# Softmax normalisation of one attention stage moved to GpSimd, with new instruction orders

## What was changed

In stage `b` alone, GpSimd multiplies each half of the exponentials in place by the reciprocals of its sums (`pool_scale`, two operations on 128x512 elements for each pair), and TensorE's transposes wait for that. The spread of the reciprocals, its two transposes and VectorE's multiplication are gone there. `ORDER` and `BANK` are new for all engines; `WARM_UP` goes from 25 to 32 and `IDLE_WORK` from 70 to 68.

```diff
-WARM_UP = 25
-IDLE_WORK = 70
+WARM_UP = 32
+IDLE_WORK = 68
...
     "pe": (
-        "wwwwwwwwwwwwwwwwwwwwwwswnwskwknsqqnaskankkkdasaddkdnddadnddsdaddsaaddddqddqaadddkkkdddnanakbddbddbddddnaaddbbd"
+        "wwwwwwwwwwwwwwwwwwwwwwswwwknwsnkswwwwwwqqnasnaakkkskdkddadndddaaddsdnsddaaddddqddqaadddkkdkddnanadbkdbddbndddd"
...
-                    pe.wait_ge(T.s["exp"], T.at(i, "exp", r + 1))
+                    if T in (B,):
+                        pe.wait_ge(T.s["scaled"], T.at(i, "scaled", r + 1))
+                    else:
+                        pe.wait_ge(T.s["exp"], T.at(i, "exp", r + 1))
...
-            pe.wait_ge(T.s["wide"], T.at(i, "wide", KT))
-            for f in range(KT):
-                last = pe.transpose(ps[:, D + f * P:D + (f + 1) * P], T.wide[:, f, :], ident[:, :])
+            if not T in (B,):
+                pe.wait_ge(T.s["wide"], T.at(i, "wide", KT))
+                for f in range(KT):
+                    last = pe.transpose(ps[:, D + f * P:D + (f + 1) * P], T.wide[:, f, :], ident[:, :])
             filled(T, last, i, "o")
...
-            yield
-            dve.wait_ge(T.s["att"], T.at(i, "att", 1))
-            ps = wait_fill(T, dve, i, "o")
-            ins = dve.tensor_tensor(T.yT[:, :, :], T.yT[:, :, :], ps[:, D:2 * D].rearrange("p (f q) -> p f q", q=P), ALU.mult)
-            release(T, ins, i, "o")
+            if not T in (B,):
+                yield
+                dve.wait_ge(T.s["att"], T.at(i, "att", 1))
+                ps = wait_fill(T, dve, i, "o")
+                ins = dve.tensor_tensor(T.yT[:, :, :], T.yT[:, :, :], ps[:, D:2 * D].rearrange("p (f q) -> p f q", q=P), ALU.mult)
+                release(T, ins, i, "o")
...
+        def pool_scale(T, i):
+
+            pool = nc.gpsimd
+            for r in range(KT):
+                yield
+                pool.wait_ge(T.s["rec"], T.at(i, "rec", r + 1))
+                v = heads_of(T, r)
+                pool.tensor_tensor(v, v, bc(bc(T.rec[:, r, :], 2, S), 1, T.blocks), ALU.mult).then_inc(T.s["scaled"], 1)
```

More of the change, by code:

```diff
@@ L109 @@
     "sp": (
-        "nskessbnsssnsfsfbsksnnddendfbndnkbdsnnkeeknbfnbynydendkyndknebkfnydbefbennfkynkeddynfkeebyfnnkndbfnbfdynednbnf"
-        "kybynekynnfbfekefnebyddfkyyyy"),
+        "nkbsssbnssssfnssskndsnfbedndnkednnebknybfdnneefkfnenekydybbnbnekfkfdydnnkbynefnkbddnynenkfdykdffeybnbnednnkdfn"
+        "ybkyfnbennbeefbkydnfkfeydyyyy"),
     "pe": (
-        "wwwwwwwwwwwwwwwwwwwwwwswnwskwknsqqnaskankkkdasaddkdnddadnddsdaddsaaddddqddqaadddkkkdddnanakbddbddbddddnaaddbbd"
-        "dbaanbddekeeddeeddqddddaqddekeebenanaedbebaddkgkdggbggbdddaabncddbcnececcdddaadceedcddcdceqdqafddddfddfebeeenn"
@@ L115 @@
[L115 to L124, removed]
@@ L125 @@
-        "ghgbdhkchbccdbdcddcaabkhhcddcddcbddecaadefedfdfdeedddfddfddfkdkfkebekbeekbehkehhgbbgbgbgegeekeecwwwccchhceeeew"
-        "wwwwwwwwwecwwecwwwcwwgcgggfgfwwfwwwckcccfwwwwcfwwwfwwwwfcwwcwwwwcwhchkfwwwfwwfhhhffwwwwfwwwwfwwwwwwwwwwwhwwwhh"
-        "hh"),
-    "act": (
[L129 to L139, removed]
@@ L140 @@
-    "dve": (
[L141 to L161, removed]
@@ L162 @@
-    "pool": (
[L163 to L169, removed]
+        "wwwwwwwwwwwwwwwwwwwwwwswwwknwsnkswwwwwwqqnasnaakkkskdkddadndddaaddsdnsddaaddddqddqaadddkkdkddnanadbkdbddbndddd"
@@ new lines @@
+        "adadddbbabdndbaekeeddeeddqddddqaddekebeenanaedbebaddkgdkggndddggbbaabdcdbncecedccdddaadedecdcdcecdqqddfaddfdfd"
+        "eeeenanbefbfdefdkkfkaagkkgddgkhgngbdddkhhckhhcccbbacbdddnbaddeaacececdddcedeqddfddddfqfddeeeebnaanefbfefdkdkka"
+        "agfkgdggngdddbadhdcdkhndkcchccbkbabddcbkehecaaceddcddeheddqfddddfqfddeebeenanefafefbkfkkaagkkkggnddgghbdhkkhdc"
+        "hnhcbccbddcabddddbaddeaaddeecdcdececqqddfddddfdfdeeeebanenafefbaafgkgdfgkkggnhkkdhbddkhckkcccddcadbhdbddabddcn"
+        "hbddceaaceecddeeddfdddfdqfddeebeeanqebffaafedkfkkangkkgbdggngdhdkhhcbnhcccbhcddbaaddbkdkecdcddaacedecddededddf"
@@ new lines @@
+        "dddfqfddqneeeeaneffafbekfkkbdaagdkgggdgdkkbddhnkckhchchchacdbbdddnbaddcbcdeaaceeddcdeeddqfdddfdafddqneebeednae"
+        "fbfefdkkagfdgkgkdknggbddaahkkhchndddbccdbcbddcadbkhhcedcaaceedcededddfdddfqfddqeeeennaefbfefbkfkkaaakkgkgdgdgh"
+        "dnghbdkkchnccchddcabbddbddbhcceaddaacdededcededdfdddfdqfddqeeeenaeffnfebkkkaagbkfnkggdbdgkdgdhkaddchbckcbhchha"
+        "cbddddbaddnccaaeddecdedeceqddfdddfdfddqnebeeeanaefbfefdkkfkagkkngbdkggnhgadhcdkccbchbcddbaadhchdbcddekddaacdee"
+        "ddcdeeddfddddfdfqqdeeebenanaebffedfdkkfgaakgghndkggbdkhcnhckkcbcbddcaabdhbdhedkcdcddaacdedecddeeddfdddfdqfddee"
@@ new lines @@
+        "beeaqnebffefanaagkfgkdgdkgkghbddknkkhchcnccbddbcaabdhbhdedcdkcddaacedddedceeddqqdfdddfddfebenneebefafefkkfkaaa"
+        "kdgkgdgdhggkhbdkchcccddcaabhhdbkcddcdbcbddecaaedfedfdfdeeddddddfffkkddkeebkbefebwwekhehhgkbbgbgbgegeeewwweckcc"
+        "chkcweeewehwecwwecwwwcwwgcggfggfwwfwwwcwwwccwwwfccfwwwfkfcwwcwwwcwwwwchwwwhfwwwfwwfhhhffwwwwfwwwwfwwwwwwwwwwwh"
+        "wwwhhhh"),
+    "act": (
+        "skkqqqqnaansaadaadakadkadaaaaddaqqaaqqaddakkaaknaabndabdabddbaabbabadaeakadeaqqddqeqaeeeabeneaaendbaadgbbgkgaa"
+        "dbbabcaeadadccaacdccecaaqqqfddaeqeaeeenenbfeffbfafadkkkgaakgghdaahhbcbkdcbbabadaacecaccacdadaqqefddeeqeqeebenf"
+        "aaeffbfafdankkkgaagdgaadhabcabkhdcbhbcbkaaccecacadaadeqfdqdeqeqbeeenefaeffnffabkkakagaakggadhbhchbakdcbbbaaddc"
+        "aeacdaacdcacaeqfddeqeqeqeeeabfenafnfabfagfakagkgkdahakbcdbchhadbbadccbcaakdceacaadafddeeqeqeebeenafqfebfafqafa"
+        "dkkakngakaggabhbdhchcbbcbaadcdeacackacadaadfeddeqqeqneeeeffnqffeafabkakkabdgaaggdaahbckhkhbcabdbdabccaaccedaca"
+        "daaefqqddeaeaqqeenbeenffefbfdafagkakdkggakbhbaackdabdabchbdhacaccceacadaafdedqeqeeqeeenfnfqefbfafakkkbaagaagdk"
+        "ghaadkchhbcbbbdbdaccaccaeaacdaadafeddeqeqeeqeefqfneffnafbakkkgaabkagdgbadhbckaahhbbcabdadccaacceadadcaaefdqqde"
+        "eqnbeeqefeaaefnffbafakkkgakaggdbhcbadkbabhchbcccadadeaacacdaadafddeeqqeqeqbeeefnaaefbffadfankgkakaghgaacbkbdkh"
+        "cbbhabaadccdeaccacaaddafdedeqeqebeeeqfaefbffqafnnaagkaakgkgadhdabckbkcbhbhabdaccedacacaadcadaeqqfddqeqebeeeenf"
+        "befffnfaakkkaagadaggahkdahckbcbhaacbdbcaccbdcaeaafdadafefddfffkkekbeeebeeehkbbgbbbggehhckeceeeeeececcccgggfcff"
+        "fcffccccchfkhhfffffhhh"),
@@ new lines @@
+    "dve": (
+        "nnsknkknnknnnsnnnsnasansaaskaksfaaakndanadnanaaandnsdaanasnananankddaaabkaakakddaaadnaaannanakdadbbbbbabbdbbab"
+        "bdbannneaananaabadbnnaaeendaneaeeeeeddaeadekeaenaannaneaaegbgggbbbgdbbkbkabbdangnbbgbagnacccakcndabnbcanacadec"
+        "cnakeccccaaccecnccadcdaacnecfeffaeefeeadfdaffefeefdnfeffaffeffafeagfdgkgngfhahgaahnhknagagkdnabgncccbnbebcbnbb"
+        "hhkbbkabbbfchcacccadcncadaabccacacnccacneennacakdacffdfeeaefeekedfdeffeffdefefnaafffaefffaaegngkfggdbgannaaakf"
+        "gagahnhhgdachnnccbbbcbnbabdfabnbhdbcbcbkabhncceccnccaacccbccanecakanckadkeackaffdaffeeeeedehfdeffdfeefefnfafff"
+        "efffakengfagaggfaghhaakanangfangkhdbenhgabcnbbbbnbcckhcbhbbbnbnabhdncccccakacckddcabancaccaaadeccecaadnaceecff"
+        "feaefebeddfeffdfefefeafknfafefaaegffggfgangaafagnkfahegnhhahagcnfcknchbbabdbbcbkbhbckbcdbbccbcakcadcncdnccckan"
+        "aahcnnbckncnaaadceaaeacfdfafeefeeedfedffedfefefafeffnfaefffbaaaefagkgagfghhgankeaangbabhbnbgbbhbbngnbcccncnbhd"
+        "bbdahckcncchccccaacncbnaaadnckcdacncakaeckafaaedcfaffdefeeeedfedffeffeefnffefnkfffdfaeakfaaeggfageghgaafahagdg"
+        "hbnankgdcckahcbbbbncbnbbbnbkhahbcncbbhacccacdccdcancaacbccnacnananckeaeadcafdkffaeefeeeedfdaaffffedeanefffekff"
+        "ffefaaegggfgnagdankfhaghghnedbkhgabbbcnbcbcbbcabnkbnabnbhbaanhacddacccnccaccnabcncchkccnacfkadaeceaakcafdffaee"
+        "feeedfedfffefeefdffkeffnffenfaakefgaggngfaahgakabahnkghhgaannanndgcccbhbfcdbbknahbcbbcbkbnebbbcccacnccdccabcdc"
+        "cncaaahnaaacedaaeakcfdfkfaeefeeedfedffefefefeffffnffdfaenkaegggfggaananknafbaghghbabbbbhbbnkhgcddcacbcbbfbaaeb"
+        "kakhchcnnhaccccadcdccacabnacccacanadnbnenkaaecdakcfffeeaefeeefddffeffdefenffaaenffaefffaeagfgggknfgahnaakhhngb"
+        "abbbbbnhgnknnbbdfngcccbcahebbdccabcchccnaccacnccccahcdbndaaakkakaaceaeaadcfffdbaefeeeedfefdffefdeeffneafaffafe"
+        "kffaaeggggfngkfanahahdhngahgnkaangnabccbcnbbcbbdbbbbnhbbcchkecnfccacacaacdbccaccdnnkcncaahacbeaaeacdffdfkaefee"
+        "eedfedffedffeefafeffffeffakegnggagafagnaakafhkhhggdaaahkngbcncbcbnnnbnbbcbbbdfbaehbccnkhbccnacccaccbaancdccabd"
+        "cnhcknaaakeaacdeadckfffaeeeeefeeddfedfffefeeffefkfffeffkanafnegfahggaagegkahaahgahdgagccafchbcbdbbbhbcbcbbbkcc"
+        "ccaabcabcccacackcdhcdkabacbcffafakfeaaeafdkffdafffeffeffeffefdedekedefekeefehbhbbhbbhebbegggbgbbgbbhgehgkbgcec"
+        "cefceeeeececeeccececececcccecccegggggccfffhgfggcfccfcffffcffcfffffcccccfccccccfchhhcfhkcfffffhffffhfffffffhfff"
+        "hhhhhhh"),
@@ new lines @@
+    "pool": (
+        "sknakaaasaakaaanaaaaakakaaaaaaaaabbaanaaeeaaaageeakeaeaagababcacanacaecacakeccafafaaeekfgfeeakaffgahhakaccabba"
+        "cakccanaaaeccaegfafaaeefefekaffakgahaakachcaanbcbcacaaccaeakfefaaaeekkffegeffaagkahkhaccaabnbacaccaaaaeeccaaff"
```

(50 more changed lines are left out.)

## What the kernel has to compute

```python
def _L1_xattn_ref(hidden_states, audio_kv, audio_attention_mask, Wq, Wk, Wv, Wo, ln_gamma, ln_beta, gate):
    ...
    scale = HEAD_DIM ** (-0.5)
    a = _layer_norm(audio_kv, ln_gamma, ln_beta)
    Q = (hidden_states @ Wq.T).reshape(B, Tt, HEADS, HEAD_DIM).transpose(0, 2, 1, 3)
    K = (a @ Wk.T).reshape(B, Ta, HEADS, HEAD_DIM).transpose(0, 2, 1, 3)
    V = (a @ Wv.T).reshape(B, Ta, HEADS, HEAD_DIM).transpose(0, 2, 1, 3)
    scores = jnp.einsum('bhtd,bhsd->bhts', Q, K) * scale
    mask = audio_attention_mask[:, None, None, :]
    scores = jnp.where(mask, scores, jnp.float32(-jnp.inf))
    attn = jax.nn.softmax(scores, axis=-1)
    out = jnp.einsum('bhts,bhsd->bhtd', attn, V)
    out = out.transpose(0, 2, 1, 3).reshape(B, Tt, D)
    out = out @ Wo.T
    return hidden_states + jnp.tanh(gate) * out
```

## The kernel as it stood

| | us |
|---|---|
| time, median of 3 runs | 1193.19 (1192.54 to 1193.25) |
| the profiled execution, its own time | 1192.25 |
| its span in the profile | 1190.5 |
| TensorE (PE) busy | 1176.5 |
| VectorE (DVE) busy | 944.6 |
| ScalarE (ACT) busy | 849.9 |
| GpSimd (POOL) busy | 613.5 |

### Its profile

One profiled execution on the slowest core, in us unless ns is written; L12 is line 12 of the kernel. 1 busy time (PEld: TensorE's weight loads), 2 busy tenths in 40 slices (PEclk: granted clock), 3 DMA queues, 4 the chain that ended last, 5 costly groups with the idle time before them and its releaser, 6 DMA issues.

```text
span 1190.5 us, 35377 instructions
## 1 busy us (share of the span) xinstructions
PE 1176.5 (99%) x13214; PEld 973.9 (82%) x13214; DVE 944.6 (79%) x2298; ACT 849.9 (71%) x2277; POOL 613.5 (52%) x1003
## 2 busy tenths in 40 slices
PE   8999999999999999999999999999999999999998
PEld 7778788787888878788788888888788787888887
DVE  4688887978778797887969688797877978779764
ACT  3777786876777777686767878777687776776443
POOL 3564654646456463754647355364654554463341
PEclk9999999999999999999999999999999999999999
DMA  7201030000001000010000001000000000000000
GB/s 234 96 12 30 2 106 1 21 6 20 21 6 36 2 20 14 2 40 2 21 9 16 29 2 31 1 22 15 7 16 15 21 1 26 8 6 2 5 2 10
DMA packets 27623, 27.91 MB, mean 23 GB/s; under 512 B 11072, under 2 KB 25408, under 8 KB 26816
## 3 DMA queue, kind: packets, MB, share of 16 engines
q1 hardware_dynamic: 26240, 24.99, 6.9%
q10 hardware_dynamic: 1216, 0.66, 0.3%
HBM read 23.53 MB, written 2.10 MB: 22 GB/s over the span
## 4 chain that ended last, share of the span: by engine, by line
PE 93%; DVE 3%; ACT 2%; issue 1%; POOL 1%; POOLq 0%; ACTq 0%; DVEq 0%
PE bank L660 10%; PE bank L540 10%; PE bank L933 10%; PE attended L615 10%; PE bank L600 9%; PE bank L943 9%; PE bank L695 6%; PE bank L666 6%; PE bank L721 5%; PE bank L684 4%; PE bank L708 3%; PE bank L653 3%; PE bank L511 3%; PE bank L434 2%; PE bank L712 2%
## 5 line engine op out<-in xcount | busy, mean ns | idle before, releaser
L587 POOL TENSOR_SCALAR p_a<-p_a,rec_a 128x256 f32<-128x256 f32 x512 | 246.7, 498 | 111.3 <-DVE rec_a L561 111.0
L576 ACT ACTIVATE p_a<-bank,nmax_a 128x256 f32<-128x256 f32 x512 | 237.8, 476 | 57.3 <-DVE nmax_a L555 55.6
L555 DVE TENSOR_REDUCE nmax_a<-bank 128x2 f32<-128x512 f32 x256 | 171.3, 681 | 22.7 <-PE bank L540 21.2
L600 PE MATMUL bank<-ident,p_a 128*128 128x128 f32 x1024 | 140.9, 274 | 0.4 <-ACT p_a L576 0.3
L540 PE MATMUL bank<-cc,q_a 64*128 64x256 f32 x1024 | 133.0, 390 | 1.6 <-ACT p_a L576 0.7
L600 PEld LDWEIGHTS bank<-ident,p_a 128*128 128x128 f32 x1024 | 116.9, 142 | 13.1 <-issue 9.3
L615 PE MATMUL attended<-p_a,v_a 128*64 128x256 f32 x1024 | 125.1, 386 | 0.0
L540 PEld LDWEIGHTS bank<-cc,q_a 64*128 64x128 f32 x1024 | 94.2, 186 | 28.4 <-issue 15.3
L576 ACT ACTIVATION_READ_ACCUMULATOR p_a<-bank,nmax_a 128x1 f32 x512 | 105.3, 206 | 0.0
L615 PEld LDWEIGHTS attended<-p_a,v_a 128*64 128x64 f32 x1024 | 67.3, 136 | 44.0 <-issue 15.2
L633 DVE COPY p_a<-bank 128x512 f32<-128x512 f32 x128 | 86.4, 680 | 15.9 <-PE bank L600 15.5
(11 more groups left out here) (265 smaller groups left out, 2892.7 us busy)
## 6 DMA issues: line engine op xcount, KB each, us to landing
xx<-in_x SPq DMA_DIRECT2D x32, 128.0 KB, 2.8
cc<-in_ctx SPq DMA_DIRECT2D x32, 128.0 KB, 2.8
wc<-in_wc SPq DMA_DIRECT2D x3, 1024.0 KB, 9.1
k_c<-in_ctx SPq DMA_DIRECT2D x16, 128.0 KB, 2.3
wb<-in_wb SPq DMA_DIRECT2D x2, 1024.0 KB, 9.1
res_a<-in_x SPq DMA_DIRECT2D x16, 128.0 KB, 2.1
out<-y_out SPq DMA_DIRECT2D x16, 128.0 KB, 2.0
wb<-in_wb SPq DMA_DIRECT2D x2, 512.0 KB, 5.1
```

The costliest lines, as they stand in the source:

```text
L555: dve.tensor_reduce(nmax_a[:, n, e, :], ps[:, :].rearrange("p (q k) -> p q k", q=KT), AX.X, ALU.max, negate=True).then_inc(A.s["max"], 1)
L576: last = act.activation(p_a[:, j % 2, n, e, qt, :], ps[:, qt * D:(qt + 1) * D], ACT.Exp, bias=nmax_a[:, n, e, qt:qt + 1], accum_out=sum_a[ ...
L587: last = pool.tensor_scalar(p_a[:, j % 2, n, e, qt, :], p_a[:, j % 2, n, e, qt, :], rec_a[:, n, e, qt:qt + 1], 1.0, ALU.mult, ALU.mult)
L600: last = nc.tensor.transpose(ps[:, kt * D + qt * P:kt * D + (qt + 1) * P], p_a[:, j % 2, n, e, qt, kt * P:(kt + 1) * P], ident[:, :])
```

## On the chip

About level: a run takes 0.43% less time than it did.

The changed kernel took 1188.38 us, the median of 8 runs (1185.91 to 1190.58), against 1193.33 us for 8 runs of the kernel before (1192.54 to 1194.10). The ratio is 0.9957, with a 95% interval of 0.9947 to 0.9968: 4.95 us or 0.4% faster.

What follows compares the result with a forecast made beforehand. TensorE was taken as the bound, busy 1176.5 of 1190.5 us. Transposes -4.5, last pair +1 and start +0.5 gave -3 us, with perhaps 0.7 us more from VectorE: 1189.5 us, range 1185.5 to 1194.0 us.

Steps and rivals of the forecast that it cites:

- The price of a transpose: Stage b, TensorE's queue: two transposes fewer for each of 16 pairs, at 0.28 us a pair, gain 4.5 us.
- GpSimd's new work: Stage b: 32 multiplications on 128x512 at 1.04 us each add about 33 us, dropped copies save 9; GpSimd has room.
- The rival by which this lateness stalls TensorE by 0.4 us a pair: Longer GpSimd queue delays scalings, stalling TensorE in fixed order: 0.4 us a pair, 1196.6 us; chance of slower 0.11.
- The last pair: Stage b there: transposes wait for sum, reciprocal and scaling in a bare chain; 1 to 1.5 us, less 0.4 us.
- that the order plays no part in the gain: TensorE's queue where pairs overlap: only what leaves it counts, so the removed transposes were counted as the full 4.5 us.
- The start: Seven more constant products at 0.11 to 0.14 us each cost up to 1 us unless filling a wait; 0.5 summed.
- VectorE's relief: Stage b: VectorE loses a multiplication of 0.415 us a pair (6.6 us); less crowded, it perhaps gives 0.7 us back.

## Afterwards

### Why the prediction was right, and where a term was off

**The outcome and its main cause.** The kernel became faster because 32 transposes left the queue of TensorE, the engine that bounds it. With two transposes of a constant put back for each pair, and all else as in the change, the time rose by 4.4 us (medians 1186.07 to 1190.51 us at the higher clock) and by 4.3 us (1190.16 to 1194.45 us at the lower one). Behind the start, the kernel then takes 1171.7 us from the first value projection to the end, where the kernel before takes 1171.9 us and the change 1167.4 us. The put-back run keeps the new orders and the scaling on GpSimd, so neither of them can be what it lost. The predicted time of 1189.5 us stands against 1188.4 us, within its range of 1185.5 to 1194.0 us. That the two are so close is partly luck: 1188.4 us is a median between two groups of runs, 1186.1 and 1190.2 us, which the forecast didn't know of.

**The price of a transpose: right.** In the kernel before, the rows of the two transposes are:

```profile
L712 PE MATMUL bank<-ident,b_qT 128*128 128x128 f32 x32 | 7.0, 300 | 0.0
```

The prediction priced two transposes by the distance to the next group, 0.28 us, and not by the 0.3 us that the profile lists for a single one, and came to 4.5 us. Put back, they measured 4.3 to 4.4 us, 0.27 us a pair. By the listed 0.3 us each the 32 would have come to 9.6 us, more than twice that. The Trainium skill, "TensorE: Matmul & The Clock Gate", Part 4, gives about 275 ns for a 128x128 transpose in a kernel; the rows here list 274 ns (`p_a`, L600) to 300 ns (this one), which agrees as a duration, but from one to the next in a full queue it is half of that: 0.14 us, by 0.27 to 0.28 us for two.

**GpSimd's new work: right.** The scaling was put at 1.04 us an operation and 24 us more in all; it measured 1.05 us, and GpSimd's busy time rose by 22.9 us, from 613.5 to 636.4 us. The rival by which this lateness stalls TensorE by 0.4 us a pair didn't come: TensorE's listed waits on GpSimd between 40 and 1080 us add up to 0.2 us.

**The last pair: about the size, but not by the reason given.** The prediction took the last pair's stage `b` for a bare chain, in which the longer way from exponential to transpose shows in full, and put +1 us net. The stage does last 1.4 us longer (21.0 against 19.6 us), and the 87.5 us behind it are the same in both. But TensorE idles for 0.1 us in it, before and after: it has other work there. Of the 1.4 us, 0.86 us are a product of stage `f` that only changed its place. What is left as a cost is some 0.5 to 0.7 us, about the 0.65 us of two constant products whose results nobody reads. No run isolates this term, and it stays open whether the stage would be shorter without them.

**What the prediction took for granted: that the order plays no part in the gain.** It reckoned that whatever leaves the queue of the bounding engine counts in full. In the old order that is wrong. With the transposes taken out of the kernel before, and its orders, banks, GpSimd's spread and VectorE's multiplication left in place, the kernel took 1192.0 us against 1193.45 us: 1.4 us by the medians, and 0.7 us by the traces behind the start, instead of 4.5 us. Some of the loss is seen: at the twelfth pair 0.28 us is won, and a wait for an exponential of ScalarE, which comes no earlier, grows from 0.30 to 0.52 us. Such waits explain 0.7 us of the 3.4 us that were lost again, and one stall of 1.0 us, for which the trace gives no cause, explains more; for the rest the trace names no cause. The new orders didn't make the gain by themselves (with the transposes in them, the kernel takes 1171.7 against 1171.9 us behind the start), but it is likely that they are what lets it through. It isn't shown: the old orders weren't tried with the scaling on GpSimd, so the new way of normalising, without the spread and VectorE's multiplication, may have a part in it. That orders and scaling together gave 4.5 us made the forecast right in sum while this step of it was incomplete.

**The start: the term that was mis-sized.** The prediction put the seven more constant products at 0.11 to 0.14 us each, at most 1 us and 0.5 us in the sum. Two things were off. First, such a product is two records, not one as a transpose is: six take 1.53 us at full clock (13.71 to 15.24 us), or 0.26 us each, and the seven 1.8 us in place of at most 1 us. Six of them stand where TensorE had waited 1.59 us, so at full clock they cost next to nothing. Second, the clock at the start wasn't in the sum at all. It stayed up in some executions and fell in others: with it up, the first value projection began at 17.06 us (seen in the run with the transposes put back, whose start is that of the change), with it down at 20.90 us, against 18.57 us in the profile before. So the start was worth about -1.5 us or +2.3 us against that profile, and about -2.8 or +1.3 us against a median run of the kernel before, whose profiled execution was 1.1 us faster than its median (an estimate: each group's median less 1193.4 us, plus the 4.5 us). This is the 4 us between the two groups of runs, 1186.1 and 1190.2 us. Not all of it falls behind 12 us: the first 22 constant products (44 records) already differ, by 0.64 us, though the profile lists a clock of 1.00 for both there. First the run whose clock fell, then the one whose clock stayed up:

```profile
1.05 7.59 PE L1255 MATMUL attended<-mean_of_all 128*128 128x128 f32 x44 [1.05 <-POOL minus_half L1261]
```

```profile
1.05 6.95 PE L1255 MATMUL attended<-mean_of_all 128*128 128x128 f32 x44 [1.05 <-POOL minus_half L1261]
```

The six products that stand where TensorE used to wait for `xx` are part of it: taken out, the kernel took 1187.9 us, all five runs had a mean clock of 0.997 to 0.999, and none came near 1186 us. With them, 11 of 22 runs were high (five of 13 of the change, six of nine with the transposes put back), without them none of five. That they hold the clock up is likely, but not settled.

The Trainium skill, same page, Part 1, says that the gate's window runs freely, so that the moment at which the clock changes differs from run to run of one kernel. The traces agree: of two kernels with the same order at the start, the clock was already at 0.50 from 12 to 14 us in the one with the 32 transposes taken out of the old orders, and fell only between 14 and 16 us in the kernel before. They show more besides: in the change's profile the clock fell at about 13 us, and in a kernel with the same start it didn't fall at all.

**VectorE's relief: not seen by itself.** The 0.7 us were a guess. Between the first value projection and the last pair's stage `b` (1083.34 us in the profile before, 1080.02 us here), the kernel with the transposes put back takes 1063.0 us and the kernel before 1064.8 us. Of these 1.8 us, 0.9 us are the product of stage `f` that moved. The other 0.9 us have roughly the size of the guess, and the last pair takes 0.7 us of them back. They hold VectorE's relief and the new orders together, and no run parts the two.

### What to carry to other kernels

Price work in a full TensorE queue by the distance between the starts of groups, and count the records: here a transpose was one, and a float32 product of 128x128x128 two. Before a stage is called a bare chain, look whether the bounding engine idles in it. In a program whose engines follow fixed orders, don't count on the full time of work taken from the bounding engine as long as the orders stay; here the same removal was worth 0.7 to 1.4 us in the old kernel and 4.3 us in the one with new orders. To judge a change of half a per cent, split the runs by granted clock first, and cut the traces at the first instruction behind the start; here that gave terms to 0.2 us where medians of the same kernel differed by 1.8 us.

### What the runs showed of the hardware that was not expected

One program has two times, 1186.1 and 1190.2 us (five and eight of 13 runs; on one chip, one and four of five). The mean granted clock was 1.000 in the first and 0.997 in the second, and both profiles taken in the second show TensorE's clock at 0.50 for nearly 7 us near the start. In the profiled run where it fell, TensorE had just done 64-column and one-column products and had waited 0.62 us; constant products behind that, six in 2.9 us, ran at half clock, and it came back to 1.00 at about 20 us. The run where it stayed up had done the same products and waited 0.55 us, so what decided between the two isn't shown. The kernel before, which idles 1.6 us there, was at 0.997 in 15 of 19 runs and 0.999 in the other four, and so had no runs as fast as the good ones of the change, nor as wide a spread.
